# Attention: value bias on GpSimd, the first unit's shift on VectorE with one maximum ahead, later queries split by GpSimd

### What is the reference?

```python
q, k, v = x @ Wq + bq, x @ Wk + bk, x @ Wv + bv      # per head, float32
scores = einsum('bhqd,bhkd->bhqk', q, k) / sqrt(D)
weights = softmax(scores)                            # second attention: causal
out = einsum('bhqk,bhkd->bhqd', weights, v) @ Wo + bo
```

### What was edited?

The value matmuls no longer add the bias with a second matmul; GpSimd adds it in place to the copied values. The first unit's queries are shifted by VectorE, directly behind the second unit's first maximum, and one maximum instead of four lies between the turn and the first score step. For later queries ScalarE writes one full row; GpSimd copies it, VectorE masks the copy's bits eight maxima later, and GpSimd subtracts.

```diff
--- before.py
+++ after.py
@@ -500,7 +500,7 @@
 class AttentionPlan:
 
 
-    EARLY, AHEAD = 2, 4
+    EARLY, AHEAD, FIRST_AHEAD, CUT_AFTER = 2, 4, 1, 8
 
     def __init__(self, causal):
         self.causal = causal
@@ -535,8 +535,9 @@
     def place(self, one):
         if one[0] in ("max", "fold"):
             self.dve_work.append(one)
+        if one[0] in ("shift", "cut"):
+            self.dve_work.append(one)
         if one[0] == "late":
-            self.dve_work.append(one)
             self.late_at[one[1]] = len(self.late_at)
         if one[0] == "max":
             self.max_at[one] = len(self.max_at)
@@ -564,16 +565,20 @@
                 late = [(left, other) for left, other in late if left]
                 if x == len(mine) // 2 and u % NG == 2 and u + 2 < len(self.units):
                     out.append(("late", self.units[u + 2][0]))
+                    late.append((self.CUT_AFTER, ("cut", self.units[u + 2][0])))
                 if x == len(mine) // 2 and u + 1 < len(self.units):
                     out += [("query", u + 1, jp) for jp in range(2)]
             out.append(("fold", u))
             late.append((self.EARLY, ("turn", u)))
+            if u == 0:
+                late.append((1, ("shift", 0)))
         return out + [other for _, other in late]
 
     def after(self, stream, one):
 
         at, n = stream.index(one) + 1, 0
-        while n < self.AHEAD and at < len(stream):
+        ahead = self.AHEAD if one[1] else self.FIRST_AHEAD
+        while n < ahead and at < len(stream):
             n += stream[at][0] == "max"
             at += 1
         return at
@@ -621,6 +626,7 @@
         q_shifted = g.sem(pre + "queries_shifted")
         pv_done, ot_done = g.sem(pre + "pv_done"), g.sem(pre + "ot_done")
         late_full, late_cut, late_low = g.sem(pre + "late_full"), g.sem(pre + "late_cut"), g.sem(pre + "late_low")
+        late_high, biased = g.sem(pre + "late_high"), g.sem(pre + "values_biased")
         tokens = g.OT[:, 0, :] if causal else g.XQ
 
         wide_from = plan.exp_at[("exp", plan.first[-1], 0)]
@@ -643,6 +649,11 @@
                 return wide_from
             return r - RING + 1 if k < 0 and r >= RING else 0
 
+        def head_values(b):
+
+            tiles = g.VA[:, 4 * b:4 * b + 4, 0:H * VW].rearrange("p t (h w) -> p t h w", w=VW)
+            return tiles[:, :, :, 0:D]
+
         def low(u, s):
 
             return max(0, P * (s - 4 * units[u][0])) if causal else 0
@@ -651,7 +662,24 @@
             @block.gpsimd
             def _(pool):
                 pool.memset(shift[:].bitcast(F32), 0.0).then_inc(cleared, 1)
-                for u in range(len(units)):
+                bias = g.r(bv).rearrange("p (h d) -> p h d", d=D).unsqueeze(1).to_broadcast([P, 4, H, D])
+                for b in range(NB):
+
+                    pool.wait_ge(ring_read, plan.query_at[("value", b)] + 1)
+                    pool.tensor_tensor(head_values(b), head_values(b), bias, ALU.add).then_inc(biased, 1)
+
+                def late_rest(i):
+
+                    k = plan.late_at[i]
+                    pool.wait_ge(late_full, k + 1)
+                    pool.tensor_copy(g.QP[:, 0, 512 * i:512 * i + 512], full[:]).then_inc(late_high, 1)
+                    pool.wait_ge(late_cut, k + 1)
+                    pool.tensor_tensor(g.QP[:, 1, 512 * i:512 * i + 512], full[:], cut[:].bitcast(F32),
+                                       ALU.subtract).then_inc(late_low, 1)
+
+                for u in range(1, len(units)):
+                    if u % NG == 2 and u + 2 < len(units):
+                        late_rest(units[u + 2][0])
                     pool.wait_ge(ring_read, plan.query_at[("turn", u)] + 1)
                     if u >= 2:
 
@@ -738,8 +766,7 @@
                     bank = ring_slot(one)
                     for x in range(4):
                         t = 4 * one[1] + x
-                        pe.matmul(bank[:, P * x:P * x + P], tokens[:, P * t:P * t + P], g.w(wv), start=True, stop=False)
-                        mm = pe.matmul(bank[:, P * x:P * x + P], g.k("ident"), g.r(bv), start=False, stop=True)
+                        mm = pe.matmul(bank[:, P * x:P * x + P], tokens[:, P * t:P * t + P], g.w(wv), start=True, stop=True)
                     mm.then_inc(ring_ps, 1)
 
                 def late_query(one):
@@ -789,6 +816,8 @@
                     lo, hi = low(u, s), 512
                     if s == 0 and u:
                         pe.wait_ge(ot_done, u)
+                    if u == 0 and s % 4 == 0:
+                        pe.wait_ge(biased, s // 4 + 1)
                     pe.wait_ge(ring_read, plan.exp_at[("exp", st, HG - 1)] + 1)
                     for j in range(HG):
                         h = HG * n + j
@@ -831,18 +860,16 @@
                                              bias=g.c("shift_rows", n % 2)).then_inc(ring_read, 1)
                         continue
                     if one[0] == "value":
-                        b = one[1]
-                        heads = g.VA[:, 4 * b:4 * b + 4, 0:H * VW].rearrange("p t (h w) -> p t h w", w=VW)
-                        nc.scalar.copy(heads[:, :, :, 0:D],
+                        nc.scalar.copy(head_values(one[1]),
                                        ps2[:, r % RING, :].rearrange("p (t h d) -> p t h d", t=4, d=D)).then_inc(ring_read, 1)
                         continue
                     if one[0] == "late":
                         i = one[1]
                         if plan.late_at[i]:
                             act.wait_ge(late_low, plan.late_at[i])
-                        nc.scalar.activation(g.QP[:, 0, 512 * i:512 * i + 512], ps2[:, r % RING, :], ACT.Identity,
-                                             bias=g.c(bq)).then_inc(late_full, 1)
-                        nc.scalar.activation(full[:], ps2[:, r % RING, :], ACT.Identity, bias=g.c(bq)).then_inc(ring_read, 1)
+                        nc.scalar.activation(full[:], ps2[:, r % RING, :], ACT.Identity, bias=g.c(bq)).then_inc(late_full, 1)
+                        act.wait_ge(late_full, plan.late_at[i] + 1)
+                        act.nop().then_inc(ring_read, 1)
                         continue
                     if one[0] == "query":
                         _, u, jp = one
@@ -880,14 +907,18 @@
                                           ps1[:, k % 2, :, 0:b - a], AX_X, ALU.max).then_inc(max_read, 1)
                         continue
 
-                    if one[0] == "late":
+                    if one[0] == "cut":
                         i, k = one[1], plan.late_at[one[1]]
-                        dve.wait_ge(ring_read, plan.query_at[one] + 1)
+                        dve.wait_ge(late_high, k + 1)
                         dve.tensor_scalar(cut[:], g.QP[:, 0, 512 * i:512 * i + 512].bitcast(I32), HIGH_BITS, None,
                                           ALU.bitwise_and).then_inc(late_cut, 1)
-                        dve.wait_ge(late_cut, k + 1)
-                        dve.tensor_tensor(g.QP[:, 1, 512 * i:512 * i + 512], full[:], cut[:].bitcast(F32),
-                                          ALU.subtract).then_inc(late_low, 1)
+                        continue
+
+                    if one[0] == "shift":
+                        dve.wait_ge(ring_read, plan.query_at[("turn", 0)] + 1)
+                        for jp in range(2):
+                            dve.tensor_tensor(q_shift[:, 0, jp, :], q_open[:, 0, jp, :].bitcast(F32), shift_row[:, 0, :],
+                                              ALU.add).then_inc(q_shifted, 1)
                         continue
 
                     u = one[1]
```

### What does the profiler show before the change?

One profiled execution on the slowest core, in us unless ns is written; L12 is line 12 of the kernel. 1 busy time (PEld: TensorE's weight loads), 2 busy tenths in 40 slices (PEclk: granted clock), 3 DMA queues, 4 the chain that ended last, 5 costly groups with the idle time before them and its releaser, 6 DMA issues. The chain is left out here.

```text
span 1834.1 us, 25946 instructions
## 1 busy us (share of the span) xinstructions
PE 1683.9 (92%) x10028; PEld 795.2 (43%) x10028; DVE 1263.6 (69%) x1804; ACT 1194.6 (65%) x2436; POOL 182.9 (10%) x171
## 2 busy tenths in 40 slices
PE   6999999999999999749999999999886699699997
PEld 3433333333333333235444444455554466344443
DVE  4888888888888887046888677675375276255555
ACT  4588888888888888735677777777546564333332
POOL 1000000000000000130000000111245000100100
PEclk9899999999999999979899999999988799699999
DMA  1000000000000000010000000000100000212220
GB/s 61 1 1 1 1 1 1 1 1 1 1 1 1 1 1 1 20 28 1 1 1 1 1 1 1 1 1 2 36 1 0 12 1 1 106 60 93 98 84 26
DMA packets 7274, 29.98 MB, mean 16 GB/s; under 512 B 680, under 2 KB 2736, under 8 KB 4848
## 3 DMA queue, kind: packets, MB, share of 16 engines
q1 hardware_dynamic: 7152, 28.33, 4.2%
HBM read 27.15 MB, written 1.18 MB: 15 GB/s over the span
## 5 line engine op out<-in xcount | busy, mean ns | idle before, releaser
L879 DVE TENSOR_REDUCE a_part_max<-a_ps 128x2 f32<-128x1024 f32 x512 | 602.3, 1220 | 87.1 <-PE a_ps L681 86.5
L864 ACT ACTIVATE a_probs<-a_ps 128x512 f32<-128x512 f32 x1024 | 533.2, 613 | 131.0 <-PE a_ps L777 128.6
L879 DVE TENSOR_REDUCE f_part_max<-f_ps 128x2 f32<-128x1024 f32 (+3 forms) x320 | 327.7, 1061 | 121.3 <-PE f_ps L681 65.3
L777 PE MATMUL a_ps<-a_q_shift,a_KA 64*128 64x512 f32 x1024 | 367.7, 448 | 3.8 <-POOL a_q_shift L660 2.6
L864 ACT ACTIVATE f_probs<-f_ps 128x512 f32<-128x512 f32 (+3 forms) x640 | 300.2, 538 | 99.8 <-PE f_ps L781 48.6
L777 PEld LDWEIGHTS a_ps<-a_q_shift,a_KA 64*128 64x128 f32 x1024 | 166.4, 187 | 291.4 <-ACT a_probs L864 275.5
L681 PE MATMUL a_ps<-a_KA,a_q_open 64*128 64x512 f32 x1024 | 277.7, 468 | 4.4 <-DVE a_part_max L879 3.7
L795 PE MATMUL a_psO<-a_probs,a_VA 128*32 128x512 f32 x2048 | 275.6, 610 | 3.9 <-ACT a_probs L864 3.9
L777 PE MATMUL f_ps<-f_q_shift,f_KA 64*128 64x512 f32 (+3 forms) x640 | 224.1, 435 | 4.8 <-POOL f_q_shift L660 2.2
L681 PE MATMUL f_ps<-f_KA,f_q_open 64*128 64x512 f32 (+3 forms) x640 | 170.3, 430 | 5.2 <-DVE f_part_max L879 4.4
L777 PEld LDWEIGHTS f_ps<-f_q_shift,f_KA 64*128 64x128 f32 x640 | 106.3, 188 | 150.2 <-ACT f_probs L864 138.5
(11 more groups left out here) (321 smaller groups left out, 1780.3 us busy)
## 6 DMA issues: line engine op xcount, KB each, us to landing
t_c_all<-c_rows SPq DMA_DIRECT2D x16, 1024.0 KB, 8.0
experts_w<-in_experts SPq DMA_DIRECT2D x1, 3264.0 KB, 10.3
W<-in_weights SPq DMA_DIRECT2D x1, 1574.0 KB, 6.3
out<-X SPq DMA_DIRECT2D x4, 256.0 KB, 6.9
K<-in_consts SPq DMA_DIRECT2D x1, 644.0 KB, 7.0
R<-in_rows SPq DMA_DIRECT2D x1, 530.0 KB, 6.0
W<-in_weights SPq DMA_DIRECT2D x1, 512.0 KB, 6.8
mx_conv_rows<-in_conv_rows SPq DMA_DIRECT2D x1, 512.0 KB, 4.1
```

Of the source, the lines that this page charges most:

```text
L777: mm = pe.matmul(bank(r)[:, lo:512], g.KA[rows, 2 * n + jp, P * s:P * s + P], q_shift[rows, u % 2, jp, lo:512], start=True, stop=not diag)
L864: nc.scalar.activation(probs[:, st % 2, j, lo:512], bank(r)[:, lo:512], ACT.Exp, scale=SCALE).then_inc(ring_read, 1)
L879: dve.tensor_reduce(part_max[:, 4 * q + 2 * jp:4 * q + 2 * jp + 2, c], ps1[:, k % 2, :, 0:b - a], AX_X, ALU.max).then_inc(max_read, 1)
```

### How fast was the old version?

| what | value |
|---|---|
| median of three runs | 1837.18 us |
| the profiled execution, its span | 1835.85 us, 1834.1 us |
| TensorE matmuls | 1683.9 us busy (92%) |
| VectorE | 1263.6 us (69%) |
| ScalarE | 1194.6 us (65%) |
| GpSimd | 182.9 us (10%) |
| mean granted clock of TensorE | 0.958 |

### What was expected?

First units were taken as chains of maxima paced by TensorE or VectorE, later units as TensorE-bound. Terms 7.0 + 4.0 + 2.0 + 2.4 = 15.4 us, forecast as 14 less: 1823 us, range 1815 to 1830.

### What happened to the run time?

The edit hardly moved the run time (-0.34%).

The changed kernel takes 1831.1 us (median of seven runs, 1830.43 to 1833.02) against 1837.18 us before (seven runs). The ratio is 0.9966, with a 95% interval of 0.9956 to 0.9975: a gain of 4.6 to 8.1 us. The time lies 1.1 us above the end of the forecast's range. Stages that the change doesn't touch, at TensorE's lower clock, move by a few microseconds from one execution to the next (told at the end), so what follows goes by stretches of the traces in which only the change differs. The two profiled executions show it: 4.8 us apart in all, they are 6.5 us apart at the last fold of the second attention, and the changed kernel gives 1.7 us back behind it, where nothing was changed. (The fold is VectorE's reduction of a unit's partial maxima to its row maxima.)

The account below looks back on a forecast made before the run.

Parts of the forecast that it names:

- The prediction's 7.0 us: Value steps of each attention's first unit: four bias matmuls leave each of four blocks, 3.5 us per attention, 7.0 in both.
- The 2.4 us forecast for the later queries: Later queries: one ScalarE pass and VectorE's subtraction leave the path six times, taken at about 0.4 us each.
- the gain of the first unit: First unit of each attention: after moved maxima and VectorE's additions, 2.0 us gained per attention, 4.0 in both.
- an earlier start of 3.0 us: First unit: with VectorE's additions and one maximum ahead, the first exponential's scores start near 74.5 instead of 77.49.
- a shorter time at the lower clock: First unit: a shorter gap may shorten the 8.6 us at clock 0.50; 1 us per attention, 2.0 in all.
- the way to a slower kernel: TensorE drops its clock again among the values, VectorE's backlog eats the earlier start: about 1841 us; slower given 0.02.

### Why was the prediction right on the values and wrong on the first unit?

The main cause of the gain is the removed bias matmuls. They stood in the steps of the first unit that make the values, which TensorE paced, and such a step fell from 2.41 to 1.52 us, four times in each of two attentions: 3.57 us each, 7.1 in all. With this part alone put into the kernel before, it took 1827.83 us against 1836.68. The prediction's 7.0 us was right in size and in reason: TensorE still paces the shorter step, and GpSimd's additions end 27 us before the values are used.

The 2.4 us forecast for the later queries (one ScalarE pass and one VectorE subtraction less at each of six blocks) agree with the traces: four steps around a block take 12.84 us instead of 13.23, and the six blocks give 2.3 us in all. Which of the two passes brought it was not tried, and the medians are too wide to show it.

The step that failed is the gain of the first unit. The prediction took about 1 us off an earlier start of 3.0 us, for VectorE's additions and three moved maxima, kept 2.0 us per attention, and added 1 us for a shorter time at the lower clock: 6 us in both. The scores did start 3.0 us earlier in the first attention (2.91 us behind the fold of the first unit's maxima instead of 5.95), but the unit got longer: from fold to the sums of the 21st step it takes 66.55 us instead of 65.57 in the first attention and 65.38 instead of 64.14 in the second. Two more kernels have the same instructions in this stretch as the one before; they took 65.54 and 64.57 us, and 64.28 and 64.70, so the loss is of the size of that spread, but the changed kernel is the longest in both. The sum of what the traces show is 7.1 + 2.3 - 2.2 = 7.2 us, inside the measured 4.6 to 8.1.

Where the 3.0 us went: in TensorE's program two maxima stand right behind the first scores, where one stood before, and they need buffers that VectorE has to read. VectorE waited 0.31 us for the shift row and added for 1.29 us before it read on, so the second scores came 3.5 us behind the first, and 2.4 us were lost by the first sums. Two later steps hold three maxima, at 3.7 instead of 2.6 us, and take 2.2 us more.

The prediction counted VectorE's additions as a load. They are a delay on the very queue that the scores depend on. Four kernels show it, with VectorE or GpSimd shifting and with one or four maxima ahead of the scores. With GpSimd shifting and all else as in the change, the first sums of the first attention come 7.96 us behind the fold instead of 9.48, and the stretch to the 21st step is 65.05 us instead of 66.55. With four maxima ahead as before, the first sums come after 11.74 us where VectorE shifts and after 10.13 where GpSimd does. So VectorE's additions cost 1.5 to 1.6 us there, whichever number of maxima is ahead (1.6 to 1.7 in the second attention). The fewer maxima ahead bring 2.2 to 2.3 us by the first sums and cost 2.2 us in the two long steps: nothing is left of them, because the maxima taken out of the front come back inside the unit. The kernel with GpSimd shifting and one maximum ahead took 1821.98 us, but most of its distance to the changed kernel lies in stages that the change doesn't touch, so its time proves nothing here.

The Trainium skill, GPSIMD Engine Reference, section Engine selection, advises VectorE over GpSimd for an elementwise addition and calls GpSimd about twice as slow with two inputs. The traces agree on the duration: the two additions took 1.29 us on VectorE and 2.50 on GpSimd. The choice turned on another thing here: TensorE was waiting for VectorE's reductions, while GpSimd had been idle for 48.5 us before its additions in the kernel before.

The 1 us per attention for a shorter time at the lower clock was too much. In the first attention the granted clock stood at 0.50 for 10.2 us before (75.8 to 86.0, where the prediction read 8.6) and for 10.2 us after (71.2 to 81.4). In the second it was shorter, 6.8 us instead of 10.2, and yet the second step's sums came only 0.3 us sooner behind the first's, as in the first attention. The early scores didn't fill TensorE, as they waited for VectorE: it was busy for 2.63 of the 4 us from 72 to 76.

Of the way to a slower kernel that the prediction named, one half came: VectorE's backlog ate the earlier start, and 1.0 to 1.2 us more. The other half, that TensorE drops to the lower clock among the thinned-out values, didn't: the granted clock stays at 1.00 in all value steps.

### What carries over to other kernels?

When work moves from an idle engine to a faster one, ask first what stands behind it in the faster engine's queue: here 2.50 us of additions on an idle GpSimd were cheaper than 1.29 us in front of the reductions that TensorE waited for. An earlier start of a stage is worth only what its second and third instruction can follow up; read TensorE's program order past the first matmul, and see whether work taken from in front comes back where it makes some steps uneven. A matmul that only adds a bias, in a stretch that TensorE paces, is worth its full issue time: four of them took 0.89 us of a step.

### What did the runs show of the hardware that was not expected?

The moment of the clock's return can cost more than a part of the change. Two kernels are compared here: the changed one with its first-unit part undone, so that GpSimd shifts and four maxima are ahead, and the changed one with GpSimd's shift alone put back, so that one is ahead. At the start of the second attention they have the same instructions, started at 826.92 and 826.38 us. The windows view (stretch, length, busy of PE, PEld, DVE, ACT and POOL, granted clock), first kernel:

```profile
832.00:836.00 4.00, 4.00 (x10) 1.73 (x8) 1.23 (x1) 2.38 (x4) 0.00 (x0) 0.50 0.00 0
836.00:840.00 4.00, 4.00 (x16) 2.29 (x14) 1.65 (x2) 1.54 (x4) 0.00 (x0) 0.52 0.01 4
```

and the second:

```profile
832.00:836.00 4.00, 4.00 (x21) 1.98 (x19) 2.70 (x4) 3.13 (x5) 0.00 (x0) 1.00 0.00 0
836.00:840.00 4.00, 4.00 (x20) 1.91 (x20) 3.71 (x5) 2.54 (x4) 0.00 (x0) 1.00 0.00 0
```

Both show TensorE busy throughout, one at 1.2 GHz and one at 2.4, and from the last fold of the first attention to the first of the second they take 144.93 and 140.76 us. Behind the last fold of the second attention, where their instructions are the same again, they take 532.8 and 528.0 us, with the granted clock at 0.50 for 98 us in the first and 82 in the second. These two stretches make 9.0 of the 9.8 us between the two profiled executions (1831.71 and 1821.95 us). The medians, 1828.43 and 1821.98 us, are 6.5 us apart; how much of that is the clock, one profiled execution of each cannot tell. The Trainium skill, TensorE: Matmul & The Clock Gate, section What's actually happening, says that the window in which activity is watched runs freely and doesn't reset when a kernel starts, so that the transition depends on where in it the first matmul lands. The stretches agree with that in so far as the same instructions got the clock back at different moments; what kept it low in the first kernel was not tried.

GpSimd's additions didn't slow VectorE's reductions: these took 1.23 us with an addition of 1.20 us running beside them, as they did before without one. The Trainium skill, SBUF — State Buffer, section Who interferes with whom, says that a tensor_reduce doesn't contend with GpSimd on this chip; the trace agrees.
